# Two attention units per score and weighing step, and the output projection as three fp32r passes

### Which function is being tuned?

```python
def attn_layer(x, Wqkv, qs, ksc, Wo):
    q, k, v = split(x @ Wqkv); q, k = rotary(l2norm(q) * qs), rotary(l2norm(k) * ksc)
    sim = where(mask, -max, einsum('bhwie,bhwje->bhwij', bq, bk2) * 8.0)
    out = einsum('bhwij,bhwje->bhwie', softmax(sim), bv2).reshape(b, n, INNER)   # INNER = 1024
    return out @ Wo
for i in range(6):
    x = attn_layer(shift_tokens(x), Wqkv[i], q_scale[i], k_scale[i], Wo[i]) + x
    x = ffn_layer(shift_tokens(x), ln_g[i], ln_b[i], W1[i], b1[i], W2[i], b2[i]) + x
```

### Which lines change?

Scores and the weighing of v work on two units (both halves of a sequence, for four heads) at a time, so TensorE does them in every other step, and the maximum, its scaling and the copy of the weighed values each take both. The output projection becomes three fp32r products of 256 columns per block of its operands; ScalarE and VectorE now split the weighed values (`attn_hi`, `attn_lo`) and, once a layer, the weights. Buffers `sq`, `by_cos`, `qk_t` become single, and `cent`, `lin_hi`, `lin_lo` share memory with feed-forward buffers. The order of pieces in each engine's steps is new.

```diff
-STEPS = TOTAL + 19
+STEPS = TOTAL + 20
+AHEAD = 3
...
-    sq = sb("sq", [P, 2, 2 * GC])
+    sq = sb("sq", [P, 2 * GC])
...
-    by_cos = sb("by_cos", [P, 2, 2 * GC])
+    by_cos = sb("by_cos", [P, 2 * GC])
...
-    qk_t = sb("qk_t", [P, 2, 4, N])
+    qk_t = sb("qk_t", [P, 4, N])
...
+        def score(r):
+            E.wait_ge(s["qk_t"], NU * (r + 1))
+            if r:
+                E.wait_ge(s["prob"], NU * r)
...
-        def w_o_mm(q, u):
...
-            for mt in range(KT):
-                for j in range(INNER // P):
-                    last = E.matmul(ps_f[0][:, mt * N + u * P:][:, 0:P], w_o[:, j, T(mt)], attn_t[:, j, T(u)],
-                                    start=j == 0, stop=j == INNER // P - 1)
+            terms = [(w, x, j) for j in range(INNER // P)
+                     for w, x in ((wo_hi, attn_hi), (wo_lo, attn_hi), (wo_hi, attn_lo))]
+            for n, (w, x, j) in enumerate(terms):
+                last = E.matmul(ps_f[0][:, mt * N:(mt + 1) * N], w[:, j, T(mt)].bitcast(F32R), x[:, j, :].bitcast(F32R),
+                                start=n == 0, stop=n == len(terms) - 1)
...
             for i in units(t, 0):
                 project(i)
-            for i in units(t, 2):
-                score(i)
-            for i in units(t, 4):
-                attend(i)
-            for i in units(t, 3):
+            for r in groups(t, 3):
+                score(r)
+            for q in passes(t, 22):
+                hidden_mm(q, 5)
+            for r in groups(t, 7):
+                attend(r)
+            for i in units(t, 5):
                 flip_prob(i)
...
+        def attend_lo(r):
+            q, g = divmod(r, NG)
+            V.wait_ge(s["attn_hi"], r + 1)
+            if q and g == 0:
+                V.wait_ge(s["w_o"], NU * q)
+            four = [t[:, 2 * g:2 * g + 2, :].rearrange("p a (u n) -> p u a n", u=NU) for t in (attn_lo, attn_hi)]
+            V.tensor_tensor(four[0].bitcast(F32R), ps_o[:, :].rearrange("p (u a n) -> p u a n", u=NU, a=2), four[1],
+                            ALU.subtract).then_inc(s["attn_lo"], 1)
```

More of the change, by code:

```diff
@@ L1373 @@
 W_DMAS = 2
-RAW = NG + KT + 1
-STEPS = TOTAL + 19
+RAW = NG + 2 + KT + 1
+OTHER = 2 + KT + 1
+STEPS = TOTAL + 20
+AHEAD = 3
+RR = 4
 def local_layers(nc, ctx, sems, io, state, kept, ident):
@@ L1421, in local_layers @@
     hid_hi, hid_lo = sb("hid_hi", [P, NJ, N]), sb("hid_lo", [P, NJ, N])
-    cent_sq = gate[:, 0:KT, :]
+    cent, cent_sq = hidden[:, 0:KT, :], gate[:, 0:KT, :]
+    lin_hi, lin_lo = hid_hi[:, NJ // 2:NJ // 2 + KT, :], hid_lo[:, NJ // 2:NJ // 2 + KT, :]
     kept_in = w_raw.ap().rearrange("p k n -> p (k n)")
@@ L1443, in width, with half_bank @@
         return min(P, DI - j * P)
-    def half_bank(odd):
-        return ps_s[:, odd, 0:2 * P]
+    def half_bank(odd, u):
+        return ps_s[:, odd, u * 2 * P:(u + 1) * 2 * P]
     def due(t, off, every, count, first=0):
@@ L1454, in units, with groups @@
         return due(t, off, 1, TOTAL)
+    def groups(t, off):
+        return due(t, off, NU, TOTAL // NU)
     def passes(t, off):
@@ L1485, in fetch_raw @@
                 elif layer:
-                    Y.wait_ge(s["w2_lo"], layer)
+                    Y.wait_ge(s["low"], OTHER * layer)
                 Y.dma_start(w_raw.ap(), io["w_qkv"][layer:layer + 1, :, :].rearrange(
                     "l p (k g n) -> (l p) k g n", k=KT, g=NG)[:, :, g, :]).then_inc(s["dma_raw"], 16)
[L1489 to L1492, removed]
+            others = [("w_o", 2, k) for k in range(2)] + [("w_1", KT, k) for k in range(KT)] + [("w_2", 1, 0)]
+            for n, (name, pieces, k) in enumerate(others):
+                if n:
+                    Y.wait_ge(s["low"], OTHER * layer + n)
                 else:
                     Y.wait_ge(s["w_lo"], NG * layer + NG)
[L1495 to L1499, removed]
+                width = io[name].shape[2] // pieces
+                Y.dma_start(raw(width), io[name][layer:layer + 1, :, k * width:(k + 1) * width].rearrange("l p n -> (l p) n")
+                            ).then_inc(s["dma_raw"], 16)
         for dst, src in ((rot_cos, "rot_cos"), (rot_sin, "rot_sin"), (band, "band")):
@@ L1509, in sp @@
                 load_cols(layer + 1)
-        Y.wait_ge(s["w2_lo"], DEPTH)
+        Y.wait_ge(s["low"], OTHER * DEPTH)
         for b in range(B):
@@ L1541, in rotated @@
             k = i % 2
+            G.wait_ge(s["qk_by_sin"], i + 1)
+            G.tensor_tensor(turned[:, k, :], by_cos[:, :], turned[:, k, :], ALU.add).then_inc(s["turned"], 1)
             G.wait_ge(s["norm2_floor"], i + 1)
[L1543 to L1548, removed]
+            if i >= RR:
+                G.wait_ge(s["prob"], i - RR + 1)
+            G.tensor_tensor(rnorm[:, i % RR, :], norm2[:, k, :], half[:, :], ALU.pow).then_inc(s["rnorm"], 1)
+            G.wait_ge(s["rnorm"], i + 1)
             kk = turned[:, k, GC:].rearrange("p (h d) -> p h d", d=DH)
-            G.tensor_tensor(kk, kk, rnorm[:, i % 4, GH:].unsqueeze(2).broadcast_to([P, GH, DH]), ALU.mult
+            G.tensor_tensor(kk, kk, rnorm[:, i % RR, GH:].unsqueeze(2).broadcast_to([P, GH, DH]), ALU.mult
                             ).then_inc(s["k_unit"], 1)
         for t in range(STEPS):
-            for q in passes(t, 20):
+            for i in units(t, 2):
+                rotated(i)
+            for q in passes(t, 19):
                 inverse_root(q)
+            for q in passes(t, 25):
+                hidden_lo(q, 0)
             for q in passes(t, 26):
                 hidden_lo(q, 1)
[L1558 to L1561, removed]
     def pe():
@@ L1591, in flip_qk @@
                 E.wait_ge(s["qk_t"], i)
-            if i >= 2:
-                E.wait_ge(s["prob_t"], i - 1)
+            if i > AHEAD:
+                E.wait_ge(s["prob_t"], i - AHEAD)
             for c in range(4):
@@ L1596, in flip_qk @@
             last.then_inc(s["turned_t"], 1)
[L1598 to L1602, removed]
+        def score(r):
+            E.wait_ge(s["qk_t"], NU * (r + 1))
+            if r:
+                E.wait_ge(s["prob"], NU * r)
             for upper in range(2):
                 for odd in range(2):
-                    r = slice(WIN * odd, WIN * odd + WIN)
-                    E.matmul(half_bank(odd)[upper * WIN:(upper + 1) * WIN, :].rearrange("p (c k) -> p c k", c=2),
-                             ident_bf[r, r], band[r, upper ^ odd, u, :].unsqueeze(1).broadcast_to([WIN, 2, P]),
+                    rows = slice(WIN * odd, WIN * odd + WIN)
+                    E.matmul(ps_s[upper * WIN:(upper + 1) * WIN, odd, :].rearrange("p (u c k) -> p u c k", u=NU, c=2),
+                             ident_bf[rows, rows], band[rows, upper ^ odd, :, :].unsqueeze(2).broadcast_to([WIN, NU, 2, P]),
@@ L1608, in score @@
                              start=True, stop=False, skip_group_check=True)
[L1609 to L1624, removed]
+            for u in range(NU):
+                for c in range(GH // 2):
+                    for upper in range(2):
+                        for odd in range(2):
+                            rows = slice(DH * odd, DH * odd + DH)
+                            first = u * P + upper * WIN
+                            q_win = qk_t[rows, c, first:first + WIN]
+                            k_all = qk_t[rows, 2 + c, :]
+                            o = half_bank(odd, u)[upper * WIN:(upper + 1) * WIN, T(c)]
+                            if upper:
+                                k_win = k_all[:, T(u)]
+                            elif u:
+                                k_win = k_all[:, WIN:WIN + P].rearrange("p (w k) -> p w k", w=2)[:, ::-1, :]
+                                o = o.rearrange("p (w k) -> p w k", w=2)
+                            else:
+                                k_win, o = k_all[:, 0:WIN], o[:, 0:WIN]
+                            last = E.matmul(o, q_win, k_win, start=False, stop=True, skip_group_check=True)
@@ L1634, in flip_prob, with attend @@
             last.then_inc(s["prob_t_ps"], 1)
[L1636 to L1650, removed]
+        def attend(r):
+            g = r % NG
+            E.wait_ge(s["prob_t"], NU * (r + 1))
+            E.wait_ge(s["v_copied"], NU * (r + 1))
+            if r:
+                E.wait_ge(s["attn_lo"], r)
+            for u in range(NU):
+                i = NU * r + u
+                for h in range(GH):
+                    o = ps_o[DH * (h % 2):DH * (h % 2) + DH, u * GC + h // 2 * P:][:, 0:P]
+                    vh = slice(h * DH, (h + 1) * DH)
+                    pt = prob_t[:, u, h, :]
+                    if u == 0:
+                        E.matmul(o, v_tok[:, i % VR, vh], pt, start=True, stop=True)
+                    else:
+                        E.matmul(o[:, 0:WIN], v_shift[:, g, vh], pt[:, 0:WIN], start=True, stop=True)
+                        last = E.matmul(o[:, WIN:P], v_tok[:, i % VR, vh], pt[:, WIN:P], start=True, stop=True)
@@ L1727, in pe @@
         for t in range(STEPS):
```

(286 more changed lines are left out.)

58 lines of the change are left out of this document (26 added, 32 removed).

### What does the profiler show before the change?

How to read it: one execution, slowest core, us unless ns; L and a number is a source line. 1 busy time by engine, 2 the same in 40 slices (tenths; PEclk the granted TensorE clock), 3 DMA queues, 4 the chain that set the end, 5 groups by cost and what they waited for, 6 DMA issues and landing times. The chain is left out here.

```text
span 3602.1 us, 85564 instructions
## 1 busy us (share of the span) xinstructions
PE 3383.3 (94%) x32144; PEld 2970.1 (82%) x32144; DVE 2583.0 (72%) x5183; ACT 2595.5 (72%) x7267; POOL 2014.8 (56%) x1536
## 2 busy tenths in 40 slices
PE   4999999389999999999999999999999999999997
PEld 3788888268888888888888888888888888888887
DVE  2258777677777877778777787777877777877774
ACT  1677776178777777777877777777777777777774
POOL 4336554565555665555655556655565555565552
PEclk8789987699999999999999999999999999999998
DMA  3110100110000100001000010000010000100000
GB/s 116 53 33 30 57 7 4 35 46 10 2 2 10 47 20 2 2 10 39 28 2 2 2 47 19 10 2 2 19 47 11 2 2 10 39 27 7 7 5 24
DMA packets 26936, 75.62 MB, mean 21 GB/s; under 512 B 4024, under 2 KB 9752, under 8 KB 25496
## 3 DMA queue, kind: packets, MB, share of 16 engines
q1 hardware_dynamic: 21360, 52.89, 4.5%
q0 software_dynamic: 4864, 16.78, 1.4%
q10 hardware_dynamic: 304, 0.47, 0.0%
HBM read 65.94 MB, written 4.19 MB: 19 GB/s over the span
## 5 line engine op out<-in xcount | busy, mean ns | idle before, releaser
L1545 POOL TENSOR_TENSOR rnorm<-norm,half 128x8 f32<-128x8 f32 x384 | 686.4, 1787 | 1143.0 <-DVE norm L1977 1143.0
L1800 ACT ACTIVATE prob<-ps_s,ebias,rnorm 128x128 f32<-128x128 f32 x1536 | 682.0, 458 | 38.4 <-DVE ebias L1989 37.3
L1982 DVE TENSOR_REDUCE negmax<-ps_s 128x4 f32<-128x512 f32 x384 | 264.2, 688 | 402.8 <-PE ps_s L1624 402.5
L1547 POOL TENSOR_TENSOR turned<-by_cos,turned 128x512 f32<-128x512 f32 x384 | 519.1, 1352 | 0.0
L1790 ACT ACTIVATE qk_t<-ps_t 128x512 f32<-128x512 f32 x384 | 231.1, 602 | 269.8 <-PE ps_t L1595 269.7
L1570 PE MATMUL ps_qk<-w_hi,x_hi 128*128 128x512 f32 x768 | 332.5, 433 | 70.9 <-DVE turned L1969 56.7
L1664 PE MATMUL ps_f<-attn_t,w_o 128*128 128x128 f32 x3072 | 358.7, 275 | 0.0
L1664 PEld LDWEIGHTS ps_f<-attn_t,w_o 128*128 128x128 f32 x3072 | 350.5, 192 | 0.1
L1996 DVE TENSOR_TENSOR prob<-prob,rinv 128x512 f32<-128x512 f32 x384 | 319.1, 831 | 13.2
L1708 PE MATMUL ps_f<-lin_hi,w_hi 128*128 128x256 f32 (+1 forms) x1056 | 311.9, 295 | 6.0 <-DVE state L2058 5.9
L1800 ACT ACTIVATION_READ_ACCUMULATOR prob<-ps_s,ebias,rnorm 128x1 f32 x1536 | 314.3, 205 | 0.0
(11 more groups left out here) (273 smaller groups left out, 9577.3 us busy)
## 6 DMA issues: line engine op xcount, KB each, us to landing
w_raw<-in_w_qkv SPq DMA_DIRECT2D x24, 768.0 KB, 4.7
w_raw<-in_w SPq DMA_DIRECT2D x12, 693.0 KB, 4.5
w_o<-in_w_o SPq DMA_DIRECT2D x6, 1024.0 KB, 4.8
w_raw<-in_w SPq DMA_DIRECT2D x6, 768.0 KB, 4.2
x_tok<-in_x SPq DMA_DIRECT2D x8, 256.0 KB, 3.9
kept<-x_t SPq DMA_DIRECT2D x8, 256.0 KB, 2.0
w_raw<-kept SPq DMA_DIRECT2D x8, 256.0 KB, 2.7
out<-rows_out SPq DMA_DIRECT2D x8, 256.0 KB, 2.2
```

Of the source, the lines that this page charges most:

```text
L1545: G.tensor_tensor(rnorm[:, i % 4, :], norm2[:, k, :], half[:, :], ALU.pow).then_inc(s["rnorm"], 1)
L1547: G.tensor_tensor(turned[:, k, :], by_cos[:, k, :], turned[:, k, :], ALU.add).then_inc(s["turned"], 1)
L1800: last = A.activation(prob[:, k, h, :], half_bank(h % 2)[:, T(h // 2)], ACT.Exp, bias=ebias[:, k, h:h + 1], scale=rnorm[:, i % 4, h:h + 1] ...
L1982: V.tensor_reduce(negmax[:, k, :].rearrange("p (c o) -> p o c", o=2), ps_s[:, :, 0:2 * P].rearrange("p o (c k) -> p o c k", c=2), AX.X, AL ...
```

### How long did it take before?

| what | value |
|---|---|
| time, median of 3 runs (lowest to highest) | 3594.81 us (3594.01 to 3600.56) |
| profiled execution, and its span | 3603.4 us, 3602.1 us |
| busy share of the span: TensorE, ScalarE, VectorE, GpSimd | 94%, 72%, 72%, 56% |
| square of q and k on ScalarE (L1773) | 599 ns each, 384 times |
| cosine products on VectorE (L1963), 128x512 | 686 ns each, 384 times |
| sine products on VectorE (L1969), two per unit | 413 ns each, 768 times |
| maximum of the scores on VectorE (L1982), 128x512 | 688 ns each, 384 times |

### Faster or slower?

Change in run time: -5.1%.

The changed kernel takes 3411.68 us (median of 4 runs, 3410.89 to 3412.10) where the kernel before took 3596.4 us beside it: a ratio of 0.9485, 95% interval 0.9469 to 0.9501, so about 185 us less. The forecast was 3514 us (3430 to 3590): the right side, but less than half of the gain.

The account below looks back on a forecast made before the run. The prediction took TensorE to bound the layers and summed 3595 - 72 (output projection) - 41 (pairing) + 25 (rotation wait) + 7 (one more pipeline step) = 3514 us, range 3430 to 3590.

Parts of the forecast that it names:

- TensorE as the bound: In the layers TensorE is busy 586.6 of 600 us, VectorE and ScalarE about 462, so shortening TensorE's stream shortens the kernel.
- The output projection, forecast -72 us: Output projection on TensorE: a pass falls from 7.14 to 5.63 us, 1.51 us less in each of 48 passes.
- Pairing, forecast -41 us: Scores and weighing of two units: halved idle weight loads at change overs, -33 us, and perhaps 8 us into scoring.
- The wait for the rotation, forecast +25 us: TensorE's wait for the rotation chain, 48.5 us before, grows by 25 us, as some steps leave little work between projections.
- One more step of the pipeline, forecast +7 us: One more pipeline step in the kernel costs about 7 us.
- The strongest other side, light steps that starve (3640 us): Steps without scores starve TensorE at the rotation, 0.8 us in each of 192, 154 us; chance of slower 0.11.

### Why was the prediction wrong?

The main cause of the 185 us is three separate savings on a TensorE that sets the pace. The output projection gives 61 us (put back alone in the changed kernel as a plain fp32 product, it cost 60.7 us). Scores and weighing of two units side by side give 47 us (with the two units alternating within the step, the changed kernel took 46.65 us more). A wait of TensorE for VectorE's rotation of q and k, which went away, gives about 46 us: cutting the GpSimd subtraction that caused it (it makes the low part of the hidden values) to an eighth took 54 us off the kernel before and 8 us off the changed one, and 54 - 8 = 46. That makes 154 of 185 us. The other 31 us were not isolated by a run; the starts of the matmuls put 16 us of them at the end of the projection of v, which now runs into scores only every other step.

- **TensorE as the bound**: right. It was busy for 587 of 600 us before and for 596 after, and each of the savings on it arrived in the time, while VectorE went from 72% to 81% busy and TensorE's listed waits for it come to under 5 us between 900 and 3300 us.
- **The output projection, forecast -72 us**: right in kind, too large. The forecast took 0.117 us for each of 48 products; measured, a block of 24 takes 2.96 us, start to start, since the first product of a block takes 0.20 us and the stream runs at 0.12. That is 5.92 us a pass instead of 5.63, so (7.14 - 5.92) x 48 = 59 us, and the run that put it back says 61.
- **Pairing, forecast -41 us**: right in kind, too small. The forecast counted 33 us for the idle weight loads ahead of weighing and guessed 8 us for scores. The run with the units alternating says 47 us. By the starts of the matmuls, scores and weighing lost 53.5 us, and the projection of v lost 16.4 us: from v to scores takes 0.21 us, from v to the transposes of weights 0.12 us. So the border from v into scores costs as well as the one from scores into weighing (0.20 us), and the weight load's idle time ahead of weighing (0.17 us) shows only the second. The Trainium skill, "TensorEngine Tiling (Array Packing)", section Key Properties, says that changing the tiling mode drains TensorE. The trace agrees at these two borders: 0.21 us into the 64-row scores and 0.20 us from there into the 64-column weighing, against 0.12 us from v to the transposes, where both pieces are 128 by 128.
- **The wait for the rotation, forecast +25 us**: this step failed, and it is most of the miss. The forecast took the wait (48.5 us) for the length of the rotation chain itself, and let it grow in steps without scores. But the chain's own instructions kept their length (square 0.60, cosine 0.69, both sines together 0.75 us); what was long was a scaling of 128x4 ahead of them, 1.57 us instead of 0.16, held up by GpSimd. In the changed kernel the wait fell to 0.4 us from 750 us on, and TensorE got only a new one of 12 us, for the copy of the transposed weights in the step with the mean. From +25 to about -46 is 71 of the 102 us by which the forecast was too long.
- **Why the change removed it**: here the runs stop, and this is a reading of the two traces that was not tried piece by piece. GpSimd's two halves of the subtraction, 1.82 us each, stand in two steps, 3.9 us apart as a rule, instead of back to back. The scaling ahead of the rotation is still held 40 times, but only twice for over 0.9 us, against 41 times before. What VectorE now has held up most is the floor of the norms (a minimum size given to them), 0.77 us in the middle where the kernel before shows 0.17; it ends 0.03 us after GpSimd's addition of the rotated halves. This floor stands behind the rotation, and no wait of TensorE names it. The order on VectorE is not the reason by itself: the kernel before with the rotation moved ahead of the maximum also lost the wait for the rotation, and took 77 us more, because the exponentials and the copies of q and k behind them came late.
- **One more step of the pipeline, forecast +7 us**: the forecast gave no source for it (an average step of the kernel before is 2887.9 us over 403 steps, 7.2 us). It is not seen by itself in the starts, and no run isolates it.
- **The strongest other side, light steps that starve (3640 us)**: it did not come; between 900 and 3300 us no wait of TensorE for the rotation is listed. But a late rotation does cost: with the rotation of every first unit of a pair held back by one block of transposes and one more reduction on VectorE, TensorE waited 150 times and the changed kernel took 93 us more.

### What carries over to other kernels?

Before a wait is priced as the length of the chain behind it, look at what its last engine did just ahead of that chain: a tiny instruction that lasts ten times its median, and ends with an instruction of another engine, is a sign of a hold. Shorten that other instruction as a test: here this took 54 us off. On a TensorE that sets the pace, read the price of the borders between pieces of different shape from the starts, and not from idle weight loads alone. And when an order is changed to free one chain, ask which other chain the freed instruction stood ahead of: moving the rotation ahead of the maximum in the kernel before cost 2%.

### What did the runs show of the hardware?

In the kernel before, a VectorE product of 128x4 elements, 0.16 us as a rule, lasted up to 1.73 us beside GpSimd's subtraction of 128x768, whose inputs lie in SBUF. All 41 that lasted over 0.9 us ended 0.02 us after such a subtraction. With GpSimd's instruction cut to an eighth, the longest was 0.46 us. A VectorE product with one input in PSUM was not held, on the timeline of the changed kernel:

```profile
2006.40 1.82 POOL L1530 TENSOR_TENSOR hid_lo<-gate,hid_hi 128x768 fp32r<-128x768 f32 x1
...
2006.70 0.68 DVE L1986 TENSOR_TENSOR by_cos<-ps_qk,cos_t 128x512 f32<-128x512 f32 x1
```

It ran inside the subtraction and took 0.68 us, as this product does in the mean (0.69 us). The profile shows the held scaling as 1.57 us of work and not as idle time, so its list of waits puts TensorE's wait down to VectorE's rotation and not to GpSimd. The Trainium skill, "SBUF — State Buffer", section "SBUF: two separate sides", says that VectorE and GpSimd share one pair of ports, which an instruction holds as an exclusive lock to its end, and that a VectorE instruction with two SBUF inputs wants that pair while GpSimd reads SBUF. The trace agrees on both sides: with two SBUF inputs 1.57 us instead of 0.16 us, with one input from PSUM 0.68 us.
